# Rows spread by POOL instead of repeated DMA, residual added on chip, new instruction orders

## What was changed

The six vectors are loaded once, to partition 0, by two small transfers, and POOL's partition broadcast spreads each to the other partitions. No tile is added by an accumulating DMA: the residual is added in SBUF by DVE or POOL (`res_added`), and a tile is stored once. The order of the loads and the lists of all four engines are new; some steps move to another engine.

```diff
 LOADS = """
-x0_half:0 x0_half:1 ctx_t:0 ctx:0 x:1 ctx_t:1 ctx:1 inv_gate:0 inv_up:0 x:2 ctx_t:2 ctx:2 x:3 ctx_t:3 ctx:3
-w_gate:0 w_gate:1 w_up:0 w_up:1 s_gate:0 s_up:0 inv_inter:0 s_down:0 w_down:0 w_down:1
+x0_half:0 x0_half:1 ctx_t:0 x:1 smooth_rows:0 ctx:0 other_rows:0 x:2 ctx_t:1 ctx:1 x:3 ctx:2 ctx_t:2 ctx_t:3
+w_gate:0 ctx:3 w_gate:1 w_up:0 w_up:1 w_down:0 w_down:1
 """
-ADDED_BY_DMA = (0, 1, 2)
+ADDED_BY_DMA = ()
 DVE_ORDER = """
...
-down_scaled1:2 down_scaled0:3 res_added0:3 down_scaled1:3 res_added1:3
...
+inverse_inter:3 down_scaled1:1 down_scaled0:2 res_added1:1 down_scaled1:2 down_scaled0:3 res_added0:3
+down_scaled1:3 res_added1:3 checked:4 checked:5 checks_summed:0 judged:0
 """
 POOL_ORDER = """
-x_rstd:0 x_rstd:1 exp_bias:1 y_mean:0 x_rstd:2 y_var:0 y_rstd:0 y_normed:0 y_var:1 y_rstd:1 x_rstd:3 exp_bias:2
-y_normed:1 rounded_gate:0 smoothed_gate:1 smoothed_up:1 scale_gate:1 exp_bias:3 y_rstd:2 rounded_gate:1
-scale_up:1 smoothed_gate:2 rounded_up:1 y_mean:3 rounded_up:2 y_var:3 y_rstd:3 rounded_gate:2 inter_made:0
-inter_clipped:0 scale_gate:3 smoothed_inter:0 scale_up:3 rounded_up:3 rounded_inter:0 inter_clipped:1
-inter_made:2 inter_clipped:2 smoothed_inter:2 inter_made:3 smoothed_inter:3 accumulated:0 accumulated:1
-accumulated:2
+x_rstd:0 spread_inv_up:0 x_rstd:1 spread_inv_inter:0 x_rstd:2 spread_s_down:0 spread_inv_gate:0 spread_s_gate:0
+y_var:0 y_rstd:0 y_normed:0 smoothed_up:0 x_rstd:3 exp_bias:2 spread_s_up:0 y_mean:1 rounded_gate:0 scale_up:0
+y_var:1 y_rstd:1 y_normed:1 smoothed_gate:1 exp_bias:3 y_rstd:2 y_normed:2 smoothed_gate:2 rounded_up:1
+smoothed_up:2 scale_gate:2 y_var:3 y_rstd:3 y_normed:3 smoothed_gate:3 smoothed_up:3 inter_made:0 inter_made:1
+smoothed_inter:0 smoothed_inter:1 rounded_inter:0 inter_made:2 inter_clipped:2 smoothed_inter:2 inter_made:3
+inter_clipped:3 smoothed_inter:3 res_added1:0 res_added0:0 res_added0:1 res_added0:2 res_added1:2
 """
...
+        def row_of(name):
+            lo, hi = ROWS[name]
+            return (smooth_all if name in SMOOTH_ROWS else other_all)[:, lo:hi]
...
-                eng.wait_ge(row_in["inv_" + NAMES[which]], 16)
+                eng.wait_ge(*made("spread_inv_" + NAMES[which], 0))
...
-                if kind in ROWS:
-                    lo, hi = ROWS[kind]
-                    to, of = (smooth_all, smooth_rows) if kind in SMOOTH_ROWS else (other_all, other_rows)
-                    sp.dma_start(to[:, lo:hi], of[:, lo:hi].partition_broadcast(P)).then_inc(row_in[kind], 16)
+                if kind == "smooth_rows":
+                    sp.dma_start(smooth_all[0:1, :], smooth_rows).then_inc(rows_in["smooth"], 16)
+                if kind == "other_rows":
+                    sp.dma_start(other_all[0:1, :], other_rows).then_inc(rows_in["other"], 16)
...
+            def spread_row(name):
+
+                pool.wait_ge(rows_in["smooth" if name in SMOOTH_ROWS else "other"], 16)
+                pool.partition_broadcast(row_of(name), row_of(name)[0:1, :]).then_inc(signal("spread_" + name, 0), 1)
...
-                    dve.wait_ge(row_in["s_gate"], 16)
+                    dve.wait_ge(*made("spread_s_gate", 0))
```

More of the change, by code:

```diff
@@ L33 @@
 LOADS = """
-x0_half:0 x0_half:1 ctx_t:0 ctx:0 x:1 ctx_t:1 ctx:1 inv_gate:0 inv_up:0 x:2 ctx_t:2 ctx:2 x:3 ctx_t:3 ctx:3
-w_gate:0 w_gate:1 w_up:0 w_up:1 s_gate:0 s_up:0 inv_inter:0 s_down:0 w_down:0 w_down:1
+x0_half:0 x0_half:1 ctx_t:0 x:1 smooth_rows:0 ctx:0 other_rows:0 x:2 ctx_t:1 ctx:1 x:3 ctx:2 ctx_t:2 ctx_t:3
+w_gate:0 ctx:3 w_gate:1 w_up:0 w_up:1 w_down:0 w_down:1
 """
 LAST_HALVES = (0, 1)
-ADDED_BY_DMA = (0, 1, 2)
+ADDED_BY_DMA = ()
 DVE_ORDER = """
-x_stats0:0 x_stats1:0 x_mean:0 x_centred:0 x_t_kept1:0 x_t_kept0:0 x_stats0:1 x_stats1:1 x_mean:1 row_max:0
@@ L41 @@
[L41 to L50, removed]
@@ L51 @@
-down_scaled1:2 down_scaled0:3 res_added0:3 down_scaled1:3 res_added1:3
+x_stats0:0 x_stats1:0 x_mean:0 x_centred:0 x_stats0:1 x_stats1:1 row_max:0 exp_bias:0 x_mean:1 x_centred:1
+x_stats1:2 x_stats0:2 x_mean:2 exp_inv:0 y_made0:0 y_made1:0 y_mean:0 row_max:1 exp_bias:1 x_stats1:3
+x_t_kept1:2 x_stats0:3 exp_inv:1 x_mean:3 smoothed_gate:0 most_gate:0 row_max:2 y_made0:1 y_made1:1 exp_inv:2
+scale_gate:0 inverse_gate:0 most_up:0 inverse_up:0 y_made0:2 y_made1:2 y_mean:2 smoothed_up:1 row_max:3 y_var:2
@@ new lines @@
+most_gate:1 most_up:1 scale_gate:1 scale_up:1 inverse_gate:1 exp_inv:3 inverse_up:1 gate_made:0 y_made0:3
+y_made1:3 y_mean:3 most_gate:2 q_kept_gate:1 inverse_gate:2 most_up:2 scale_up:2 inverse_up:2 up_made:0
+gate_made:1 q_kept_gate:2 most_gate:3 scale_gate:3 inverse_gate:3 up_made:1 most_up:3 scale_up:3 inverse_up:3
+inter_clipped:0 gate_made:2 inter_clipped:1 q_kept_gate:3 most_inter:0 scale_inter:0 inverse_inter:0 up_made:2
+most_inter:1 scale_inter:1 gate_made:3 inverse_inter:1 rounded_inter:1 q_kept_inter:0 up_made:3 most_inter:2
@@ L52 @@
+down_scaled0:0 scale_inter:2 inverse_inter:2 down_scaled1:0 down_scaled0:1 most_inter:3 scale_inter:3
+inverse_inter:3 down_scaled1:1 down_scaled0:2 res_added1:1 down_scaled1:2 down_scaled0:3 res_added0:3
+down_scaled1:3 res_added1:3 checked:4 checked:5 checks_summed:0 judged:0
 """
 ACT_ORDER = """
-x_centred:1 exp_made:0 probs_t_kept:0 x_t_kept1:1 exp_made:1 probs_t_kept:1 y_squared:0 x_t_kept1:2 x_t_kept0:2
-y_squared:1 x_centred:3 exp_made:2 x_t_kept1:3 probs_t_kept:2 checked:0 rounded_up:0 q_kept_gate:0 y_squared:2
@@ L56 @@
-exp_made:3 silu_loaded:0 checked:2 probs_t_kept:3 q_kept_up:0 q_kept_gate:1 checked:3 y_squared:3 q_kept_up:1
-silu_made:0 q_kept_up:2 q_kept_gate:2 silu_made:1 checked:4 rounded_gate:3 checked:5 q_kept_gate:3 q_kept_up:3
-silu_made:2 silu_made:3 q_kept_inter:1 rounded_inter:2 q_kept_inter:2 rounded_inter:3 q_kept_inter:3
+x_t_kept1:0 x_t_kept0:0 exp_made:0 probs_t_kept:0 x_t_kept1:1 x_t_kept0:1 x_centred:2 y_squared:0 exp_made:1
+probs_t_kept:1 x_t_kept0:2 x_centred:3 exp_made:2 probs_t_kept:2 y_squared:1 x_t_kept0:3 x_t_kept1:3
@@ L59 @@
+q_kept_gate:0 y_squared:2 rounded_up:0 exp_made:3 probs_t_kept:3 rounded_gate:1 q_kept_up:0 y_squared:3
+q_kept_up:1 rounded_gate:2 silu_loaded:0 rounded_up:2 silu_made:0 silu_made:1 rounded_gate:3 q_kept_up:2
+rounded_up:3 silu_made:2 q_kept_up:3 checked:0 silu_made:3 q_kept_inter:1 rounded_inter:2 q_kept_inter:2
+rounded_inter:3 q_kept_inter:3 checked:1 checked:2 checked:3
 """
 POOL_ORDER = """
-x_rstd:0 x_rstd:1 exp_bias:1 y_mean:0 x_rstd:2 y_var:0 y_rstd:0 y_normed:0 y_var:1 y_rstd:1 x_rstd:3 exp_bias:2
@@ L67 @@
 """
 PE_ORDER = """
[L69 to L73, removed]
@@ L74 @@
-projected_up:3 lowered0:0 q_turned_inter:1 lowered1:0 lowered0:1 flag_summed:0 q_turned_inter:2 lowered1:1
-lowered0:2 q_turned_inter:3 lowered1:2 lowered0:3 lowered1:3
+x_turned1:0 x_turned0:0 scored:0 probs_turned:0 x_turned1:1 x_turned0:1 attended0:0 attended1:0 scored:1
+x_turned1:2 x_turned0:2 probs_turned:1 attended0:1 scored:2 attended1:1 x_turned0:3 probs_turned:2 x_turned1:3
+attended0:2 attended1:2 q_turned_gate:0 scored:3 projected_gate:0 probs_turned:3 q_turned_up:0 attended0:3
+attended1:3 q_turned_gate:1 q_turned_up:1 projected_up:0 projected_gate:1 q_turned_gate:2 projected_up:1
@@ L76 @@
+q_turned_up:2 projected_gate:2 q_turned_gate:3 projected_up:2 q_turned_up:3 projected_gate:3 q_turned_inter:0
+projected_up:3 lowered0:0 q_turned_inter:1 lowered1:0 lowered0:1 q_turned_inter:2 lowered1:1 lowered0:2
+q_turned_inter:3 lowered1:2 lowered0:3 lowered1:3 flag_summed:0
 """
@@ L195, in build @@
         w_in = [[sem(f"w_{n}_in{c}") for c in range(2)] for n in ("gate", "up", "down")]
-        row_in = {k: sem(f"row_{k}_in") for k in ROWS}
+        rows_in = {"smooth": sem("smooth_rows_in"), "other": sem("other_rows_in")}
         warm_made, consts_made, ident_made = sem("warm_made"), sem("consts_made"), sem("ident_made")
@@ L311, in smooth_inter @@
             if first_here("smoothed_inter", n):
-                eng.wait_ge(row_in["inv_inter"], 16)
+                eng.wait_ge(*made("spread_inv_inter", 0))
             eng.wait_ge(*made("inter_clipped", n))
@@ L451, in add_by_dma @@
                 pool.dma_start(out[t], res[:, t, :], accum_op=ALU.add).then_inc(stored[t], 16)
-            step = both(pool) | {"x_rstd": inverse_deviation_x, "y_rstd": inverse_deviation_y,
+            def spread_row(name):
+                pool.wait_ge(rows_in["smooth" if name in SMOOTH_ROWS else "other"], 16)
+                pool.partition_broadcast(row_of(name), row_of(name)[0:1, :]).then_inc(signal("spread_" + name, 0), 1)
+            step = both(pool) | {f"spread_{name}": lambda _, name=name: spread_row(name) for name in ROWS} | {
+                "x_rstd": inverse_deviation_x, "y_rstd": inverse_deviation_y,
                                  "accumulated": add_by_dma}
@@ L625, in up_out @@
                 if n == 0:
-                    dve.wait_ge(row_in["s_up"], 16)
+                    dve.wait_ge(*made("spread_s_up", 0))
                 dve.wait_ge(*made("projected_up", n))
```

(2 more changed lines are left out.)

## The computation

```python
x = x + softmax(layernorm(x) @ ctx.T) @ ctx          # per batch: 128x1024, 128x1024
y = layernorm(x).astype(bfloat16)
qg, sg = dynamic_quant(y * inv_gate)                 # round(v / scale), scale = max|v| / 127 per row
qu, su = dynamic_quant(y * inv_up)
gate = (qg @ w_gate.T) * sg * s_wgate                # 1024 -> 512
up = (qu @ w_up.T) * su * s_wup
inter = clip(silu(gate) * up, -10, 10).astype(bfloat16)
qi, si = dynamic_quant(inter * inv_inter)
out = x + (qi @ w_down.T) * si * s_wdown             # 512 -> 1024
```

## Where the time went without the edit

| what | value |
| --- | --- |
| time, median of 3 runs | 89.09 us (88.52, 89.09, 89.80) |
| span of the profiled execution, slowest core | 86.3 us (the cores: 82.5 to 86.3) |
| PE, matmuls | 58.8 us busy, 68% |
| DVE (VectorE) | 56.3 us busy, 65% |
| POOL (GpSimd) | 44.4 us busy, 51% |
| ACT (ScalarE) | 40.3 us busy, 47% |
| moved by DMA | 18.71 MB, mean 217 GB/s |
| HBM read and written | 14.94 MB and 3.67 MB |

### One profiled run, no edit

One profiled execution on the slowest core, in us unless ns is written; L12 is line 12 of the kernel. 1 busy time (PEld: TensorE's weight loads), 2 busy tenths in 40 slices (PEclk: granted clock), 3 DMA queues, 4 the chain that ended last, 5 costly groups with the idle time before them and its releaser, 6 DMA issues.

```text
span 86.3 us, 1059 instructions; the slowest of 8 cores (82.5 to 86.3 us)
## 1 busy us (share of the span) xinstructions
PE 58.8 (68%) x318; PEld 34.9 (40%) x318; DVE 56.3 (65%) x117; ACT 40.3 (47%) x59; POOL 44.4 (51%) x58
## 2 busy tenths in 40 slices
PE   5974806996938025999944999599679999960000
PEld 5963805591428022449432345444344423410000
DVE  1096183216931996559997389999999999685000
ACT  6000027203180555956899949599991355300000
POOL 3015012000574189995899637999678787430000
PEclk9999999569999995559996599999999999999555
DMA  0969998999799999989999999310000000999993
GB/s 3 290 180 296 332 340 279 319 304 292 245 325 361 357 342 334 338 219 228 329 249 338 363 395 380 150 80 11 4 0 0 0 0 0 55 213 213 140 266 105
DMA packets 4760, 18.71 MB, mean 217 GB/s; under 512 B 528, under 2 KB 528, under 8 KB 3984
## 3 DMA queue, kind: packets, MB, share of 16 engines
q1 hardware_dynamic: 4320, 17.04, 61.0%
q0 software_dynamic: 432, 1.57, 11.8%
HBM read 14.94 MB, written 3.67 MB: 216 GB/s over the span
## 4 chain that ended last, share of the span: by engine, by line
DMA 23%; PE 15%; DVE 15%; POOL 13%; ACT 9%; issue 8%; SPq 7%; DVEq 0%; POOLq 0%
DMA xs<-x 23%; PE wide_ps L753 8%; PE wide_ps L810 4%; POOL inter_b L300 4%; DVE most L598 4%; ACT yb L494 3%; DVE inter L629 2%; ACT junk_act L527 2%; SPq L371 2%; POOL contexts L292 2%; DVE xs L638 2%; SPq L375 2%; DVE gate L620 2%; SPq L369 2%; ACT L512 1%
## 5 line engine op out<-in xcount | busy, mean ns | idle before, releaser
L753 PE MATMUL wide_ps<-contexts,probs_t 128*128 128x512 f32 x16 | 11.9, 874 | 2.8 <-ACT probs_t L488 2.7
L740 PE MATMUL score_ps<-contexts,xnt 128*128 128x128 f32 x64 | 9.1, 303 | 2.3 <-ACT xnt L475 1.3
L559 DVE BATCH_NORM_STATS2 x_st<-xs 128x6 f32<-128x512 f32 x8 | 5.2, 687 | 8.4 <-DMA xs<-x 8.4
L740 PEld LDWEIGHTS score_ps<-contexts,xnt 128*128 128x128 f32 x64 | 8.8, 218 | 3.7 <-issue 3.7
L728 PE MATMUL turn_ps<-ident,ys 128*128 128x128 f32 x32 | 4.7, 288 | 7.7 <-ACT ys L469 6.7
L590 DVE SCALAR_TENSOR_TENSOR ys<-wide_ps,exp_inv,xs 128x512 f32<-128x512 f32 x8 | 5.9, 747 | 5.9 <-PE wide_ps L753 5.9
L598 DVE TENSOR_REDUCE most<-contexts 128x1 f32<-128x1024 f32 x8 | 9.7, 1209 | 0.0
L527 ACT ACTIVATE junk_act<-w_f 128x2048 bf16<-128x2048 uint16 x5 | 9.5, 1901 | 0.0
L810 PE MATMUL wide_ps<-w_f,qi_t 128*128 128x512 bf16 x32 | 8.2, 388 | 0.1
L795 PE MATMUL gate_ps<-w_f,q_gate_t 128*128 128x512 bf16 x32 | 7.9, 387 | 0.0
L292 POOL TENSOR_SCALAR contexts<-contexts,q_inv 128x1024 f32<-128x1024 f32 x6 | 7.2, 1197 | 0.9 <-DVE q_inv L605 0.7
(11 more groups left out here) (81 smaller groups left out, 110.7 us busy)
## 6 DMA issues: line engine op xcount, KB each, us to landing
contexts<-ctx_t SPq DMA_DIRECT2D x4, 512.0 KB, 12.3
contexts<-ctx SPq DMA_DIRECT2D x4, 512.0 KB, 15.8
w_f<-w_gate SPq DMA_DIRECT2D x2, 1024.0 KB, 25.5
w_f<-w_up SPq DMA_DIRECT2D x2, 1024.0 KB, 28.8
w_f<-w_down SPq DMA_DIRECT2D x2, 1024.0 KB, 27.0
xs<-x SPq DMA_DIRECT2D x3, 512.0 KB, 14.5
out<-ys SPq DMA_DIRECT2D x3, 512.0 KB, 21.4
out<-xs POOLq DMA_DIRECT2D x3, 512.0 KB, 7.5
```

Of the source, the lines that this page charges most:

```text
L740: last = pe.matmul(scores, xnt[:, t, c, :], cts[:, t, c, :], start=(c == 0), stop=(c == DC - 1))
L753: pe.matmul(wide_ps[h][:], probs_t[:, t, :], cs[:, t, half(h)], start=True, stop=True).then_inc(signal(f"attended{h}", n), 1)
```

## On the chip

Run time went up by 62.3%.

The changed kernel takes 143.74 us (median of 6 runs, 142.72 to 145.49) against 89.10 us for the kernel before: a ratio of 1.623, 95% interval 1.608 to 1.638. It is 55 us slower. A ratio compares only runs in the chip's faster state, so it differs a little from the quotient of the medians, which are over all runs. The profiled execution took 145.49 us, its slowest core 143.6 us; all eight cores lie between 136.6 and 143.6 us, so this is no matter of one core.

What follows compares the result with a forecast made beforehand. Input transfers were taken to bound the kernel where the change acts first. From 89.1 us, 5 came off for sooner loads and 2 for plain stores, and 2 were added for waits on POOL: 84 us, range 78 to 90.

Steps and rivals of the forecast that it cites:

- the price of the broadcasts: On POOL, six broadcasts of 4,608 columns in all, estimated at the smoothing's rate as some 11 us of work.
- The 2 us of waits: On POOL, predicted to stand near 65 us busy: waits for it charged at 2 us of the kernel's time.
- strongest way to a slower kernel: Broadcasts at twice the estimate or more delay second and third tile's deviation on POOL; about 91 us, slower overall 0.19.
- The load step: At the input loads: last x tile eighth instead of twelfth, landing 8 to 9 us sooner, 5 us counted at the end.
- The step at the end: At the last stores: plain stores, each byte written once, should give back about 2 us.
- The residual adds on POOL: Five adds moved onto POOL, each priced like the 128x512 smoothing of 1.19 us.

## Looking back

### Why the prediction was wrong

The forecast was 84 us, in a range of 78 to 90; 143.74 us were measured. The main cause is what POOL does between a broadcast and any other instruction: it stands idle for 5.9 to 13.6 us at each change of kind, in either direction. The changed order has eight changes, 70.4 us of gaps, in a stretch where the second to fourth tile need POOL for the deviation, the bias of the exponent and the normalisation. With the rows loaded by repeated DMA again and all else as changed, the kernel took 87.38 us; with the six broadcasts side by side, two changes instead of eight, it took 98.86; with five together and one alone, four changes, 111.97. Each gap begins with a pair of sequencer records named MODIFY_POOL_CONFIG: eight pairs, none, two and four in these kernels. The times with two and with four changes, 97 and 110 us, were worked out from the gaps before they were measured, and came within 2 us. What POOL does in a gap stays open: no run shows it.

- **The step that failed is the price of the broadcasts.** The prediction took the rate of POOL's smoothing, 2.48 us for 1024 columns, for the six broadcasts, which made 11 us of work, and let all waits on POOL cost 2 us of the time. As work 11 us was even too much: 0.80 us for 512 columns and 1.30 us for 1024 make 6.3 us in all. The 2 us of waits is the term that failed: with the broadcasts the kernel took 56.4 us more than with the rows loaded by repeated DMA (143.74 against 87.38). The price is not in the instruction. A duration from another instruction on the same engine says nothing on what the engine does to get from one to the other, and the trace of the kernel before, where POOL never ran a broadcast, could not show it. The range should have been wider on the slow side for an instruction that no row prices.
- **The forecast's strongest way to a slower kernel had the right place and the wrong size.** It let the broadcasts hold up the second and third tile's deviation in POOL's order, and said 91 us. Just that happened: the data for the second tile's deviation were ready at 12.4 us and POOL started on it at 31.9; for the third's they were ready at 17.1, and it started at 54.9. But it doubled a price for each broadcast, where the price is for each change of kind and many times the broadcast's own time (5.9 to 13.6 us against 0.8 to 1.3).
- **The load step was right in direction.** Sooner x tiles were forecast at 8 to 9 us for the last one, 5 us of it at the end. In the changed kernel the third tile's statistics start at 15.55 us instead of 20.38, and the last tile, issued at 5.85 us, lands 15.1 us later, at 20.9 instead of 27.8: 6.8 us sooner. DVE is held up by POOL by then and starts on it at 33.25. With the rows loaded by repeated DMA, where two 512 KB rows stand ahead of it again, the last tile is there 5.0 us sooner, and 2.7 us of it are left at the last residual add. No run has the full load gain without the gaps, so the 5 us at the end were not tested.
- **The step at the end missed what was moved there.** Plain stores do land sooner, 3.2 us instead of 7.2 for the last 256 KB. But the new order puts the looks at the weights behind the last add, and the flag takes over as the end: it is made at 138.57 us in the changed kernel, 5 us before the span's end, and PE's branch on it lasts 3.8 us of these. Without broadcasts the stretch from the last add to the end is 8.5 us, longer than the 7.5 of before; with the looks left out as well it is 4.8, and the time was 85.38 instead of 87.38 us, on another chip, by ratios to the kernel before (0.977 and 0.9945) whose intervals overlap. The diff showed these steps behind the last add; they were not priced.
- **The residual adds on POOL were a little dearer** than the 1.19 us assumed, 1.46 us each, and POOL's busy time is 55.5 us, not 65. Neither matters beside the gaps.

With the rows loaded by repeated DMA, the rest of the change gives a ratio of 0.9945 to the kernel before: within what the interval leaves (0.989 to 1.000), no gain worth 7 us. That kernel has the two large rows in its queue again and a scale row that comes late, so it does not measure the forecast gain by itself.

### What to carry to other kernels

An instruction that an engine has not run in any trace at hand has two prices, its own time and what the engine does around it; look for extra instructions in the compiled list, for the sequencer's records of them in the trace (here pairs named MODIFY_POOL_CONFIG, one at the start of each gap), and for "issue" gaps on both sides of its first use. Where each change of kind costs 6 to 14 us, put all such instructions in one run of the engine's list: that alone took 143.74 us to 98.86. Here even that costs more than it saves: with the rows loaded by repeated DMA the kernel took 87.38. And when a list of steps is rearranged, ask of each step that went behind the last result whether the end of the program waits for it.

### What the hardware showed that was not expected

- The gap at a change is longer while loads come in. Where it lay within the loads it was 10.1 to 13.6 us on the slowest cores (seven gaps in three kernels), and 8.7 to 13.6 us on all eight cores; when the loads were over, 5.8 to 7.4 us (seven gaps in two kernels). Position in the program goes along with this, but it is not all: the changed kernel's third gap, at the same place in POOL's list and begun at 30.6 to 33.6 us on every core, was 12.9 to 13.6 us on the four cores whose loads ended at 45.3 to 47.1 us, and 8.7 to 9.3 us on the four whose loads ended at 43.2 to 44.2. That the load traffic is the cause is likely and was not tested by itself.
- The way back costs about 1 us more than the way in: 7.43, 7.15, 7.12 and 7.01 us ahead of plain elementwise instructions, 6.03, 5.92 and 5.84 us ahead of a broadcast, all without load traffic.
